# An adaLN block of attention and a feed-forward part: idle products, key products and selection products placed anew, and decoding moved ahead

## What was changed

In words: `STEPS_AT_START` goes from 4 to 8, with `steps_before(n) = max(8, 2n + 2)` in place of 2n, so that two groups are decoded before unit 2 and later ones two steps further ahead. Idle products are added at eight places, and grow from 2 to 3 and from 4 to 10 at two more. The fourth key product of half 0 gets bank 4 and comes ahead of the attention with the others, without its wait. On PE, `stack_qk(1)` moves from ahead of the transposes to behind unit 0's gate and up products; ScalarE's `qk_high(1)` and VectorE's `split_qk(1)` move accordingly. On VectorE the first four row maxima of half 1 come ahead of unit 1's multiplication and the others right behind it, and decode steps are spread otherwise. On GpSimd the bias addition of half 1 comes ahead of its low parts. ScalarE runs a tiny Exp behind unit 1. The whole diff:

```diff
--- before.py
+++ after.py
@@ -63,7 +63,7 @@
 N_LN1, N_LNC, N_LN2 = 0, 2, 4
 DECODE_STEPS = 4
 EARLY = 2
-STEPS_AT_START = 4
+STEPS_AT_START = 8
 H1_UNIT = 12
 
 
@@ -258,6 +258,10 @@
 
             return 4 * h + (q % 4 if h else pieces(0)[q][0])
 
+        def key_bank(h, b):
+
+            return b if h == 0 and b < 3 else 4 if h == 0 else 4 + b % 3
+
         def low_maker(k):
 
             pool = k >= HT and k % 2
@@ -389,7 +393,7 @@
                     if k >= RING:
                         act.wait_ge(*low_maker(k - RING))
                         act.wait_ge(pv_done, k - RING + 1)
-                    src = ps[:, 4 * h + b % 3, c0:HALF]
+                    src = ps[:, key_bank(h, b), c0:HALF]
                     act.activation(PF[:, k % RING, c0:], src, ACT.Exp, scale=SCALE).then_inc(p_full, 1)
                     act.activation(PH[:, k % RING, c0:], src, ACT.Exp, scale=SCALE).then_inc(p_hi, 1)
 
@@ -489,11 +493,14 @@
             spread(2)
             norm2_h0((2, 3))
             stage_h0()
+            gelu(0, 0, False)
             qk_high(1)
-            for n in range(2):
-                gelu(n, n, False)
-                inter_hi(n, n, False)
-                (split_gu, split_d)[n](1, 1)
+            inter_hi(0, 0, False)
+            split_gu(1, 1)
+            gelu(1, 1, False)
+            inter_hi(1, 1, False)
+            split_d(1, 1)
+            act.activation(silu_t[:, 1, :], silu_t[:, 0, :], ACT.Exp)
             spread(3)
             max_rows(1)
             exps(1, 0, 2 * HT)
@@ -594,9 +601,9 @@
             gate_floor(gb_b[:], gb_b[:]).then_inc(gb_ready, 1)
             low_gu(pool, 1, 1, 1)
             low_d(pool, 1, 1, 1)
+            add_bias(1)
             for b in range(1, 2 * HT, 2):
                 probs_low(pool, 1, b, b + 1)
-            add_bias(1)
             rsqrt(N_LN2 + 1)
             pool.wait_ge(wgu_lo, GROUPS)
             pool.wait_ge(wd_lo, GROUPS)
@@ -760,7 +767,7 @@
 
             def steps_before(n):
 
-                return STEPS_AT_START + 2 * (n - 2)
+                return max(STEPS_AT_START, 2 * n + 2)
 
             def inter_full(n, b, later=True):
                 dve.wait_ge(up_done, n + 1)
@@ -849,24 +856,24 @@
                 bn(i)
             aggregate(0, N_LN2)
             rotate(1)
+            split_v(1)
             dve.wait_ge(rstd_ready[N_LN2], 1)
             dve.scalar_tensor_tensor(nbias[:], mv[:, 0:HT, 0], -1.0, rstd[:, N_LN2, :], ALU.mult,
                                      ALU.mult).then_inc(nbias_ready, 1)
             norm2(0, (0, 1))
+            decode(1, 1, 2)
             stage_h0()
-            split_v(1)
+            decode(1, 2, 3)
+            inter_full(0, 0, False)
+            decode(1, 3)
             split_qk(1)
-            decode(1, 1, 3)
-            inter_full(0, 0, False)
             inter_low(dve, 0, 0, False)
-            decode(1, 3)
+            row_max(1, 0, HT)
             inter_full(1, 1, False)
+            row_max(1, HT, len(pieces(1)))
             inter_low(dve, 1, 1, False)
-            row_max(1, 0, HT)
-            decode_more(0, 1)
-            row_max(1, HT, len(pieces(1)))
             for b in range(0, 2 * HT, 2):
-                decode_more(min(4, 1 + b // 2), min(4, 2 + b // 2))
+                decode_more(b, b + 2)
                 probs_low(dve, 1, b, b + 1)
 
             for n in range(2, UNITS + 2):
@@ -965,6 +972,7 @@
             pe.wait_ge(idle_ready, 1)
             stay_warm(WC_B, 10)
             transpose1(0)
+            stay_warm(WC_B, 3)
 
             pe.wait_ge(a64_in, 16)
             for k in range(KT):
@@ -974,6 +982,7 @@
             pe.wait_ge(silu_ready, 1)
             pe.wait_ge(wmod_in[0], 16)
             mod_columns(bank(CA_B, KT), CA, False).then_inc(moda_done, 1)
+            stay_warm(5, 2)
             pe.wait_ge(wsum_ready, 1)
             mm(bank(WO_B, D), a64[:, A_LAT:A_LAT + 4 * DC], wsum[:]).then_inc(wo_done, 1)
 
@@ -1051,13 +1060,13 @@
                 c0 = first_col(h, b)
                 pe.wait_ge(m_ready, h + 1)
                 pe.wait_ge(ones_ready, 7)
-                if b >= 3:
+                if b >= 3 and h:
                     pe.wait_ge(p_full, k - 2)
                     pe.wait_ge(p_hi, k - 2)
                 diag = b >= HT * h
-                last = mm(ps[:, 4 * h + b % 3, c0:HALF], KS[:, P * b:P * (b + 1)], QS[:, h, c0:], True, not diag)
+                last = mm(ps[:, key_bank(h, b), c0:HALF], KS[:, P * b:P * (b + 1)], QS[:, h, c0:], True, not diag)
                 if diag:
-                    last = mm(ps[:, 4 * h + b % 3, c0:c0 + P], identb[:], maskb[:, 1, :], False, True)
+                    last = mm(ps[:, key_bank(h, b), c0:c0 + P], identb[:], maskb[:, 1, :], False, True)
                 last.then_inc(st_done, 1)
 
             def attend(h, b, k):
@@ -1152,32 +1162,35 @@
             transpose_c(0)
             project_c(1, 0, 2)
             project_qkv(0)
+            stay_warm(5, 1)
             stack_qk(0)
             project_c(1, 2, HT)
+            stay_warm(5, 2)
             scores(0, 0, HT)
             max_rows(0)
-            stay_warm(0, 2)
-            key_scores(0, 0, 0)
-            key_scores(0, 1, 1)
-            key_scores(0, 2, 2)
+            stay_warm(0, 3)
+            for b, k in blocks(0):
+                key_scores(0, b, k)
             pe.wait_ge(var_ready[N_LNC + 1], 1)
             mod_columns(bank(MODB_B)[:, M_SB:M_SB + KT], SB, True)
+            stay_warm(5, 3)
             attend(0, 0, 0)
-            key_scores(0, 3, 3)
+            stay_warm(5, 1)
             attend(0, 1, 1)
             attend(0, 2, 2)
             attend(0, 3, 3)
             mod_columns(bank(MODB_B)[:, M_CB:M_CB + KT], CB, True).then_inc(modb_done, 1)
             transpose_c(1)
+            stay_warm(5, 2)
             output(0)
             pe.wait_ge(modb_ready, 2)
             products(bank(MODB_B)[:, D:2 * D], [(silu[:, k:k + 1].to_broadcast([P, P]), wmod_b[:, k, (GB - 2) * D:(GB - 1) * D])
                                   for k in range(KT)]).then_inc(gb_done, 1)
             project_qkv(1)
-            stay_warm(7, 4)
-            stack_qk(1)
+            stay_warm(7, 10)
             transpose2(0)
             gate_up(0, 0, 0, 0, 0, first=True, later=False)
+            stack_qk(1)
             pe.wait_ge(h_full, 1)
             pe.wait_ge(h_full_dve, 1)
             gate_up(1, 0, 0, 0, 1, later=False)
```

## What the kernel has to compute

```python
mod = (silu(c) @ wmod).reshape(1, 6, 1, -1)
sa, ca, ga, sb, cb, gb = ...                      # 256 columns each
ga = sign(ga) * max(abs(ga), 0.25)                # gb as well
h = layernorm(x) * (1 + ca) + sa                  # x: 1024 x 256
x = x + ga * attention(h)
h = layernorm(x) * (1 + cb) + sb
x = x + gb * ffn(h)
```

## The kernel as it stood

| | us |
|---|---|
| median of 3 runs | 223.62 (221.26 to 226.83) |
| the profiled execution | 223.54 |
| its span, first to last instruction | 221.70 |
| PE busy | 198.0 (89%) |
| DVE busy | 128.7 (58%) |
| ACT busy | 98.2 (44%) |
| POOL busy | 69.6 (31%) |
| mean granted TensorE clock | 0.938 |

### Its profile

How to read it: one execution, slowest core, us unless ns; L and a number is a source line. 1 busy time by engine, 2 the same in 40 slices (tenths; PEclk the granted TensorE clock), 3 DMA queues, 4 the chain that set the end, 5 groups by cost and what they waited for, 6 DMA issues and landing times. The chain is left out here.

```text
span 221.7 us, 3054 instructions
## 1 busy us (share of the span) xinstructions
PE 198.0 (89%) x1041; PEld 161.4 (73%) x1041; DVE 128.7 (58%) x238; ACT 98.2 (44%) x161; POOL 69.6 (31%) x64
## 2 busy tenths in 40 slices
PE   7899988979658599998979799999899999999991
PEld 2798658547436268787867698898588888888891
DVE  0547575839583538898979886633933233233234
ACT  2213435536331868446262447644252543543420
POOL 4326932490150356000021000441615615615200
PEclk9956996969958799999999999999999999999999
DMA  6999665200000000000000000000020000000002
GB/s 207 351 298 261 207 216 188 97 0 3 0 0 0 1 0 3 0 0 1 3 0 0 0 0 3 1 0 1 13 85 1 0 0 0 0 0 0 3 0 95
DMA packets 4765, 11.31 MB, mean 51 GB/s; under 512 B 560, under 2 KB 1744, under 8 KB 4624
## 3 DMA queue, kind: packets, MB, share of 16 engines
q1 hardware_dynamic: 4336, 10.82, 15.5%
q10 hardware_dynamic: 416, 0.33, 0.5%
HBM read 10.09 MB, written 1.05 MB: 50 GB/s over the span
## 5 line engine op out<-in xcount | busy, mean ns | idle before, releaser
L928 PE MATMUL ps<-H,WS 128*128 128x512 f32 x384 | 95.9, 398 | 6.0 <-ACT wmod_flat L459 4.0
L928 PEld LDWEIGHTS ps<-H,WS 128*128 128x128 f32 x384 | 70.8, 191 | 22.1 <-ACT wmod_flat L459 5.0
L928 PEld LDWEIGHTS ps<-WS,IS 128*128 128x128 f32 x384 | 49.8, 191 | 3.2 <-issue 0.6
L928 PE MATMUL ps<-WS,IS 128*128 128x256 f32 x384 | 51.3, 283 | 0.4 <-DVE wmod_flat L781 0.2
L465 ACT ACTIVATE IS<-wmod_flat 128x512 fp32r<-128x512 f32 x32 | 20.2, 633 | 59.1 <-PE ps L928 33.1
L771 DVE TENSOR_TENSOR wmod_flat<-ps,wmod_flat 128x512 f32<-128x512 f32 x32 | 22.1, 689 | 29.6 <-PE ps L928 18.5
L299 DVE TENSOR_TENSOR IS<-wmod_flat,IS 128x512 fp32r<-128x512 f32 x32 | 22.3, 697 | 26.4 <-ACT IS L465 25.7
L308 POOL TENSOR_TENSOR WS<-wbuf,WS 128x1024 fp32r<-128x1024 f32 x10 | 23.9, 2389 | 36.6 <-ACT WS L444 36.6
L313 POOL TENSOR_TENSOR WS<-wbuf,WS 128x512 fp32r<-128x512 f32 x10 | 13.3, 1327 | 42.5 <-ACT WS L453 42.3
L459 ACT ACTIVATE wmod_flat<-ps 128x512 f32<-128x512 f32 x32 | 18.8, 586 | 5.9 <-PE ps L928 5.8
L547 POOL TENSOR_TENSOR rstd<-var,power 128x4 f32<-128x4 f32 x6 | 8.2, 1371 | 40.7 <-DVE var L629 33.5
(11 more groups left out here) (124 smaller groups left out, 218.6 us busy)
## 6 DMA issues: line engine op xcount, KB each, us to landing
wbuf<-packed SPq DMA_DIRECT2D x8, 384.0 KB, 17.4
wbuf<-scales SPq DMA_DIRECT2D x8, 384.0 KB
wmod_flat<-wmod SPq DMA_DIRECT2D x1, 1024.0 KB, 9.8
out<-head SPq DMA_DIRECT2D x4, 256.0 KB, 2.2
head<-x SPq DMA_DIRECT2D x1, 576.0 KB, 3.9
wmod_flat<-wmod SPq DMA_DIRECT2D x1, 512.0 KB, 5.6
head<-x SPq DMA_DIRECT2D x1, 512.0 KB, 7.4
rope_sb<-rope SPq DMA_DIRECT2D x2, 256.0 KB, 11.6
```

Source lines behind the costliest of these rows:

```text
L928: return pe.matmul(o, lhsT, rhs, start=start, stop=stop)
```

## On the chip

Change in run time: -4.5%.

The changed kernel takes 213.58 us (median of 4 runs, 211.41 to 214.89), the one before 223.64 (median of 4, 221.26 to 226.83). The ratio is 0.955, with a 95% interval of 0.942 to 0.969: about 10 us faster. Forecast were 211.5, and 206.5 to 216.5 as the range.

A forecast was written before the change was run, and what follows sets the result against it. TensorE (PE), running nearly all the work in strict order, loses time to low clock and waits. Terms up to unit 3 sum to -7.3 us, g adds -4.7: 223.5 - 12.0 = 211.5 us, range 206.5 to 216.5.

The forecast's parts named there:

- d: Scores of half 1 to end of max products: maxima ahead of unit 1's multiplication end the 4.4 us wait, -7.2 us.
- a: Start to scores of half 0: added idle products cost time where PE has no gap, +0.9 us.
- b: Attention of half 0: key products ahead and idle products hold PE's clock up, -1.2 us.
- c: Output product of half 0 to scores of half 1: selection products behind unit 0, order alone gives nothing, -0.1 us.
- e: Before half 1's first exponential: the tiny Exp pulls the table load into ScalarE's wait, -0.9 us.
- f: Half 1's attention, first exponential to unit 3: more decode steps, VectorE and GpSimd block each other, 13.8 us, +1.2.
- R1: Rival: VectorE and GpSimd don't collide much in half 1's attention, its term is -1.5, total 208.8 us; chance 0.15.
- g: Units 3 to 12: decode steps two further ahead remove PE's stalls from waiting for gelu's bank, -4.7 us.
- R2: Rival: idle products don't hold the clock near the start, half 0's attention and the selection products; centre 215 us, chance 0.2.
- R4: Rival: the kernel gets slower because PE's clock falls and stays low through units 0 to 12; chance 0.01.

The follow-up runs named there:

- experiment 4: Changed kernel with half 1's selection products back ahead of the transposes, their high parts and subtraction also moved earlier: 210.89 us, ratio 0.935.
- experiment 5: Changed kernel with the decode steps as before, four around the attention of half 1 and two fewer ahead of each unit: 215.80 us, ratio 0.970.
- experiment 6: Changed kernel with all eight row maxima of half 1 back behind unit 1's multiplication and low part: 214.63 us, ratio 0.954.
- experiment 7: Changed kernel without the tiny Exp behind unit 1 (the early table load): 212.40 us, ratio 0.954.
- experiment 8: Changed kernel with GpSimd's bias addition of half 1 back behind its four low parts: 213.24 us, ratio 0.959.
- experiment 9: Changed kernel, maxima still ahead, with decode steps 1 to 3 of group 1 late, where they were before: 211.81 us, no ratio.
- experiment 10: Changed kernel with group 1's decode steps 1 to 3 late and all eight maxima behind unit 1's multiplication and low part: 216.93 us, ratio 0.971.
- experiment 11: Changed kernel with all eight low parts of half 1's probabilities on VectorE, none on GpSimd: 209.61 us, ratio 0.947.
- experiment 12: Changed kernel with half 1's selection products back ahead of the transposes and without four idle products behind the CA and SA columns: 210.64 us, ratio 0.949.
- experiment 2: Changed kernel with only the idle products of before, none in the new places: 215.31 us, ratio 0.951.
- experiment 3: Kernel before with all the change's idle products and nothing else: 224.22 us against 224.95, ratio 0.979.

## Review

### Why the prediction was right, and where its reasons weren't

**The sum** came out at 211.5 and the profiled execution at 211.41, with no stretch off by more than 0.3 us. Two reservations. The median is 2.1 us above the sum: the prediction set the sum against one execution of before that happened to be like its median, and took for granted that the changed kernel's would be too. And a term can have the right size for a wrong reason: d did.

**a, idle products near the start: size right, not settled.** +0.76 against +0.9. But kernels whose PE program is the same up to the scores of half 0 reach them at 27.1 to 30.6 us (the changed kernel and experiments 4 to 11), before at 28.2; the moments at which the clock falls and rises differ by more than the term. Two pairs of profiles point opposite ways: without four of the products the scores came 1.1 us earlier (experiment 12), without any of the added ones 0.8 us later (experiment 2). So that the size came out is luck as far as is known, and whether the products hold the clock in some executions stays open.

**b, attention of half 0: right.** The clock held in every profile with the idle products (2.38 to 2.39 us, and 2.67 once, in experiment 3), and without them half the attention was low.

**c, selection products behind unit 0: right for these two profiles, but it hid a choice.** "The order by itself gives nothing" was worked out against before's low selection products. At the high clock, which held from the ten idle products to the end of unit 1 in eleven of the twelve profiles that have them (in experiment 11 it fell during unit 0; experiment 2 shows the loss without them), the old place is the better one by 0.74 us, and by 1.8 in the medians. The step that was missing is the obvious sum: 10 idle products and 1.9 us of selection products against the wait for the tiles.

**d, the maxima: size right, cause wrong.** I wrote that VectorE did unit 1's multiplication ahead of the first maxima, and that placing them ahead ends the wait. Undoing just that costs 1.3 us, not 7.2. In the profile of before the multiplication started only at 60.5 us, 4.4 behind the first scores, since gelu (L459) stood on ScalarE behind the weight split (L444), and the split waited for decode step 3 of group 1 (L753), at 57.9 to 58.9. VectorE and then ScalarE, before:

```profile
57.90 0.95 DVE L753 SCALAR_TENSOR_TENSOR wbuf<-dec_b,wbuf 128x768 f32<-128x768 f16 x1
60.53 0.69 DVE L771 TENSOR_TENSOR wmod_flat<-ps,wmod_flat 128x512 f32<-128x512 f32 x1 [1.68 <-ACT wmod_flat L459]
```

```profile
58.89 1.06 ACT L444 ACTIVATE WS<-wbuf 128x1024 fp32r<-128x1024 f32 x1 [1.70 <-DVE wbuf L753]
59.85 0.58 ACT L459 ACTIVATE wmod_flat<-ps 128x512 f32<-128x512 f32 x1
```

The change has that step done at 53.1, ahead of K and Q's subtraction, and gelu at 55.0:

```profile
52.12 0.95 DVE L760 SCALAR_TENSOR_TENSOR wbuf<-dec_b,wbuf 128x768 f32<-128x768 f16 x1
```

```profile
54.01 1.05 ACT L448 ACTIVATE WS<-wbuf 128x1024 fp32r<-128x1024 f32 x1
54.96 0.58 ACT L463 ACTIVATE wmod_flat<-ps 128x512 f32<-128x512 f32 x1
```

Either move takes away most of the wait: 0.8 us of it is left with the maxima back (experiment 6), none with the steps back (experiment 9). With both undone 4.7 of the 7.5 us are back. In before the multiplication was later still, because the step stood behind a low part that came 3 us later than here; that this is the remaining 2.8 was not run. The rows put most of it where it would be: before's wait is 1.8 us longer than in experiment 10 (4.4 against 2.6), and its low piece loses about 0.7 more (half of 4.79 us of work against 1.7).

The step that failed: I read who PE waited for (the maxima), and not who the maxima had waited for.

**e, table load: right**, 0.72 in the trace on both sides, and not visible in the times.

**f, attention of half 1: right, and shown.** The sum over both engines gave 13.8 us; it was 13.83 to 14.01 in seven profiles with these decode steps and low parts (the changed kernel twice, experiments 4, 7, 8, 9 and 12). That "PE then waits in this stretch whatever its clock" came out too: in experiment 7 half of the stretch ran at the low clock, and it was no longer.

```profile
63.06:76.89 13.83, 10.85 (x45) 7.86 (x46) 11.91 (x12) 10.52 (x20) 5.32 (x5) 0.75 0.01 1
```

In experiments 6 and 10, where the maxima come late, the stretch took 15.04 and 14.46 us; why was not followed up. Removing one engine's share shortened it by 1.4 us while it gave VectorE more work (experiment 11), and taking away four decode steps by 1.5 (experiment 5). Rival R1 is out. GpSimd's low parts and VectorE's steps stretch each other: 0.95 became 1.92 us beside a low part on GpSimd. The Trainium skill (SBUF — State Buffer, section Who interferes with whom) has this as a rule for a VectorE instruction with two SBUF inputs beside a GpSimd one that reads SBUF, and the trace agrees. One sign named in the prediction came out in part only: of GpSimd's low parts just the first took over 1.5 us (1.67, then 1.39), and the rest of the stretching stood in VectorE's rows. What the prediction did not do is ask for the cheaper side: by its own two numbers, 1.13 us on GpSimd and 0.62 to 0.69 on VectorE for the same low part, the split between the engines was a loss.

**g, decoding ahead: right** to 0.01 us, and the decode steps alone (experiment 5).

**R2, the clock,** appears as a spread on every kernel and not as a case of its own. Of the twelve profiles with the added idle products (one lacks four of them), only the changed kernel's two have the clock up throughout behind 22 us. The other ten have it low in a part of the attention of half 1, and in five of these (experiments 4, 7, 8, 9 and 12) the stretch was longer by 0.1 us at most. That the clock sets the changed kernel's median 2.2 us above its profile is likely by the mean clocks (0.944 to 0.952 against 0.974); no profile shows it. **R4** was far off.

### What to carry to other kernels

When an engine waits, follow the chain back behind the one it names, and undo one move at a time: two moves that each remove the same wait look like one that is worth all of it. Two engines that stretch each other's instructions, as these rows show, should be added up, not laid side by side; it can be cheaper to give all of that work to the faster one. A profile is one execution: where the clock depends on its moments, set a sum against several.

### What the runs showed of the hardware

PE's clock was low for 10.1 us at the start of the changed kernel while PE was busy for all of them (10.12 of 10.12): this work is products of one and 32 columns, products of 256, transposes and two idle products. Later it stayed up through 13.91 us in which PE was busy for 8.91, with products of 512 columns in between; but the same instructions were low for a part of that stretch in experiments 7, 8 and 9 (mean granted clock 0.75, 0.88 and 0.88). So in these rows the busy share of a stretch doesn't tell whether the clock holds, and one profile doesn't tell whether it will hold in the next execution.

The same PE program reached the same product, the scores of half 0, at 27.12, 27.25, 27.28, 28.57, 28.62, 28.75, 28.87, 28.92, 30.45 and 30.60 us in ten profiles. In the three at 27.1 to 27.3 the clock was low for about 7 us, from about 13 on (10.1 us in the changed kernel), and in the two above 30 there is a second low piece between 25 and 29 us. The spread of 3.5 us is larger than any single term here but d and g.
